# Channel sums of a scan: 128 equal columns of ones in place of one column

### Which function is being tuned?

```python
def _selective_scan(u, delta, Bm, Cm):
    decay = jnp.exp(-delta)
    inp = u * Bm
    def step(h, x):
        d, i, c = x
        h = h * d + i
        return (h, jnp.sum(h * c, axis=-1))     # over the 192 channels
    _, ys = jax.lax.scan(step, h0, xs)
    return ys.T[..., None]

def _block(x, ...):
    h = _layernorm(x, g, bt)
    uv = h @ Wi.T + bi
    u, v = uv[..., :D], uv[..., D:]
    uc = _dwconv_causal(u, cw, cb)
    delta = jax.nn.softplus(uc @ wd.T + bd_)
    Bm, Cm = uc @ wB.T + bB_, uc @ wC.T + bC_
    y = _selective_scan(uc, delta, Bm, Cm) * jax.nn.sigmoid(v)
    return x + (y @ wo.T + bo)
```

### What was edited?

The tile of ones gets 128 columns, and all of them are the moving operand of each sum. Each tile of tokens then fills 128 columns of the bank with 128 equal copies of its sum, and ScalarE reads every 128th column. Stationary operand, number of matmuls, waits and their order are as before.

```diff
+SUMW = 128
...
-        ones = sb("ones", [P, 2])
+        ones = sb("ones", [P, SUMW])
...
-                    ac.copy(y[:], MM[3][:, 0:TPC]).then_inc(s["ac_y"], 1)
+                    ac.copy(y[:], MM[3][:, 0:SUMW * TPC:SUMW]).then_inc(s["ac_y"], 1)
...
                     def sums(tiles):
                         for t in tiles:
                             for h in range(H2):
-                                r = pe.matmul(MM[3][:, t:t + 1], hc[0:PH[h], k % 2, h, t * P:(t + 1) * P], ones[0:PH[h], 0:1],
+                                r = pe.matmul(MM[3][:, SUMW * t:SUMW * (t + 1)], hc[0:PH[h], k % 2, h, t * P:(t + 1) * P], ones[0:PH[h], :],
                                               start=(h == 0), stop=(h == 1))
                         return r
```

### Where does the old version spend its time?

One profiled execution on the slowest core, in us unless ns is written; L12 is line 12 of the kernel. 1 busy time (PEld: TensorE's weight loads), 2 busy tenths in 40 slices (PEclk: granted clock), 3 DMA queues, 4 the chain that ended last, 5 costly groups with the idle time before them and its releaser, 6 DMA issues.

```text
span 701.8 us, 11800 instructions
## 1 busy us (share of the span) xinstructions
PE 627.6 (89%) x4212; PEld 542.8 (77%) x4212; DVE 449.4 (64%) x1067; ACT 373.5 (53%) x944; POOL 287.5 (41%) x286
## 2 busy tenths in 40 slices
PE   1468999999999999898888887988999999999997
PEld 1357877877888788787877787657777899999997
DVE  6698999898899888565866654455666233333334
ACT  1766765866676666256647787454655322222220
POOL 5886677667656666345644221121000011111110
PEclk9979999999999999798999999999999999999999
DMA  6600010002000000000002000254100599999973
GB/s 128 174 0 2 1 63 11 1 2 64 9 2 7 1 0 1 1 1 0 1 1 58 12 1 1 68 136 189 59 2 0 133 306 317 307 309 325 327 245 108
DMA packets 24066, 59.23 MB, mean 84 GB/s; under 512 B 5496, under 2 KB 13040, under 8 KB 24008
## 3 DMA queue, kind: packets, MB, share of 16 engines
q1 hardware_dynamic: 19616, 53.70, 23.9%
q0 software_dynamic: 4128, 4.57, 3.5%
q10 hardware_dynamic: 264, 0.20, 0.1%
HBM read 53.70 MB, written 1.57 MB: 79 GB/s over the span
## 4 chain that ended last, share of the span: by engine, by line
PE 61%; DVE 16%; ACT 9%; issue 6%; POOL 5%; DMA 2%; SPq 0%; ACTq 0%; DVEq 0%; POOLq 0%
PE mm L184 14%; PE mm L1784 8%; PE op L1802 7%; PE op L184 6%; PE mm L1790 5%; PE mm L949 4%; DVE uc L799 4%; ACT xn L395 2%; PE tp L896 2%; PE op L1770 2%; PE op L1772 2%; DVE YN L1530 1%; DVE hs L843 1%; DVE sl2T L1605 1%; PE mm L1698 1%
## 5 line engine op out<-in xcount | busy, mean ns | idle before, releaser
L1396 POOL DMA_DIRECT2D oall<-osb x30 | 20.8, 693 | 181.8 <-DVE osb L1618 181.8
L1626 DVE SCALAR_TENSOR_TENSOR ac<-mm,b1b,gl 128x128 f32<-128x128 f32 x128 | 36.0, 344 | 91.3 <-ACT gl L1493 91.3
L1493 ACT ACTIVATE gl<-mm,b1b 128x128 f32<-128x128 f32 x128 | 36.6, 368 | 97.6 <-PE mm L1790 97.6
L799 DVE SCALAR_TENSOR_TENSOR uc<-u,pc,uc 128x512 f32<-128x512 f32 (+1 forms) x96 | 76.3, 809 | 18.8 <-ACT uc L530 16.6
L184 PE MATMUL mm<-uchi,whi_z 128*128 128x512 f32 (+1 forms) x160 | 66.7, 417 | 3.0 <-ACT dec L569 3.0
L395 ACT ACTIVATE xn<-X,nb,rs 128x192 f32<-128x192 f32 x80 | 37.3, 538 | 58.7 <-POOL nb L268 58.7
L184 PE MATMUL mm<-uchi,wlo_z 128*128 128x512 f32 (+1 forms) x160 | 64.1, 401 | 0.0
L1784 PE MATMUL mm<-sl2T,w1b 128*128 128x128 f32 x512 | 62.5, 275 | 0.0
L1784 PEld LDWEIGHTS mm<-sl2T,w1b 128*128 128x128 f32 x512 | 61.2, 192 | 0.2
L306 POOL TENSOR_TENSOR sglo<-sig,sghi 128x512 fp32r<-128x512 f32 x16 | 24.1, 1508 | 65.8 <-ACT sghi L545 65.7
L1802 PE MATMUL op<-w2b,ac 128*128 128x192 f32 x256 | 50.2, 339 | 0.2 <-DVE ac L1626 0.2
(11 more groups left out here) (287 smaller groups left out, 1705.3 us busy)
## 6 DMA issues: line engine op xcount, KB each, us to landing
w1b<-w SPq DMA_DIRECT2D x32, 768.0 KB, 8.4
w2b<-w SPq DMA_DIRECT2D x32, 384.0 KB, 4.6
wsl<-wsl SPq DMA_DIRECT2D x8, 576.0 KB
b2b<-b SPq DMA_DIRECT2D x32, 96.0 KB, 6.4
oall<-osb POOLq DMA_DIRECT2D x30, 96.0 KB, 7.2
wst_z<-wz SPq DMA_DIRECT2D x4, 576.0 KB, 4.9
wst_u<-wu SPq DMA_DIRECT2D x4, 384.0 KB, 3.7
out<-X SPq DMA_DIRECT2D x8, 192.0 KB, 2.3
```

The source lines that it names most:

```text
L799: dv.scalar_tensor_tensor(out=o, in0=u[r, p, h, :, k:k + S], scalar=pc[r, l, h, W1 + k - 1:W1 + k], in1=o, op0=ALU.mult, op1=ALU.add).then ...
L1493: ac.activation(gl[:, n % 2, c, :], MM[2 * (n % 2) + 1][:, c * P:(c + 1) * P], ACT.Gelu_apprx_tanh, bias=b1b[:, k, HID // P + c:HID // P + ...
L1626: dv.scalar_tensor_tensor(out=ac2[:, n % 2, c, :], in0=MM[2 * (n % 2)][:, c * P:(c + 1) * P], scalar=b1b[:, k, c:c + 1], in1=gl[:, n % 2, ...
```

### What were the times without the change?

| | |
|---|---|
| time, median of 3 | 705.6 us (702.92 to 707.56) |
| profiled execution: time, span | 703.5 us, 701.8 us |
| TensorE matmul busy, share of the span | 627.6 us, 89% |
| TensorE weight load busy | 542.8 us, 77% |
| VectorE busy | 449.4 us, 64% |
| ScalarE busy | 373.5 us, 53% |
| GpSimd busy | 287.5 us, 41% |
| matmuls of the sums (L949), 256 instructions | 40.2 us busy, 252 ns mean of one |
| their weight loads | 40.3 us busy, 193 ns mean of one |

### What was predicted before the run?

TensorE was taken as the tower's tightest engine, VectorE nearly as full. Groups at 1.17 against 1.16 us add under 0.4 us, waiting to copy y at most 0.8 us: 706.3 us, 700.5 to 713 in 8 of 10 cases.

### What happened to the run time?

Run time went up by 1.5%.

The kernel with 128 columns took 714.56 us (median of 4, 712.34 to 718.49), the kernel before 704.89 us on the same chip: ratio 1.0146, 95% interval 1.011 to 1.0182. It is slower by about 10 us, 1.5%, outside the forecast range. Executions over 1.5% above the fastest of their kernel are left out of every ratio and median here; only the run with 64 columns had any, three of ten at 714.4 to 716.4 us.

The account below looks back on a forecast made before the run.

Parts of the forecast that it names:

- naive gain of 8.4 us: Sums in the tower: 0.033 us saved per one-column matmul, eight per group, 32 groups; the prediction did not believe it.
- the extra: Sums' one-column group: time above the 0.112 us pace, put down to three row-count changes of about 0.09 us each.
- strongest rival: Sums' row-count changes: load waits for the whole stream, 13 us, path keeps about 11, 717 us; slower by over 1%: 0.14.

### Why was the prediction wrong?

The forecast was no change, 706.3 us, between 700.5 and 713; measured were 714.56 us beside 704.89 us.

**The main cause.** The sums alternate between stationary operands of 128 and of 64 rows. At each change the next weight load does not go ahead of the running matmul: it waits until the moving columns ahead have streamed. With 128 columns that wait is about 0.1 us longer than with one, at four changes in each of 32 groups: 13.8 us more on TensorE, of which the kernel kept 9.7 (714.56 against 704.89 us). Eight matmul instructions, the sums of two tiles of tokens, took 1.16 us with one column, 1.37 with 64 and 1.59 with 128. With the same 128-column sums in another order, so that half the changes remain, they took 1.20 us and the kernel was back at the time before (ratio 0.9978, 0.9956 to 1.0001). With the second part of the channels filled up from 64 to 128 rows with zeros, so that no row count changes, they took 0.83 us at 128 columns and 0.83 us at one: without a change of rows the width costs nothing.

The price of one change is (1.16 - 0.83) / 4 = 0.08 us behind one column and (1.59 - 0.83) / 4 = 0.19 us behind 128. From weight load to weight load it is 0.09 and 0.20 us: two instructions and a change take 0.31 and 0.41 to 0.42 us, two instructions without one 0.22. The 0.1 us between the two prices is the stream of one instruction of 128 columns, not of the two that lie ahead of a change.

The Trainium skill, TensorEngine Tiling (Array Packing), Key Properties, states that a change of tiling mode, not merely of the tile, drains TensorE. These prices agree with that if going from 128 to 64 rows is such a change of mode; no run here tests whether it is.

**What held.** TensorE's sums do stand on the path: a chain of waits that had them at 11.3% before has them at 18.3% after. Streaming 128 columns does hide where the rows stay equal. A naive gain of 8.4 us, read from the slower pace of one-column matmuls (0.145 us against 0.112), was rightly struck out: that pace comes from the changes of rows. With the strided copy, the wide tile of ones and the new addresses, but one moving column, the kernel took 704.52 us (ratio 1.0004, 0.9984 to 1.0025), so these cost nothing that shows.

**The step that failed.** The forecast put one change of row count at 0.09 us for 128 columns as well as for one, and so said that the extra "stays with 128 columns". The number came from the expert stage of the kernel before, where sixteen matmuls of 128 rows precede sixteen of 64: the time to the next line's start was 1.88 us where the pace gave 1.79. But that measures only what lies ahead of the boundary. The loads there, on PEld, show the whole of it:

```profile
562.50 0.19 PEld L1784 LDWEIGHTS mm<-sl2T,w1b 128*128 128x128 f32 x1
...
562.81 0.19 PEld L1790 LDWEIGHTS mm<-sl2T,w1b 64*128 64x128 f32 x2
```

From load to load it is 0.31 us, where loads otherwise follow each other at 0.11: the change costs 0.20 us with 128 columns, not 0.09. The missing half is the load itself. Elsewhere a load starts 0.1 us ahead of its matmul, under the matmul before; here the first 64-row matmul starts in the record with its load, at 562.81, so that the second half of the price falls into the next line's time. With 0.20 in place of 0.09 the sum would have been 0.11 x 4 x 32 = 14 us more on TensorE; measured are 13.8.

That the same 0.09 gave 1.17 us for eight one-column instructions, against 1.16 measured, was luck, and it hid the error: half the price of a change behind 128 columns happens to equal the whole price of one behind a single column (0.31 - 0.22 = 0.09).

**How much of it the path kept.** The forecast named this mechanism as its strongest rival, at 13 us, of which the path would keep 11, 717 us, and gave a time over 1% longer a chance of 0.14. The loop kept less, 8.5 of the 12.0 us of its first fourteen steps. Steps of 15.6 us, which TensorE had set, grew by the full 0.8 to 16.4; steps of 16.4 us stayed, since before the change they were held by a chain through ScalarE, VectorE and GpSimd without the sums, and had that much slack. Such a step of the kernel before, from 159.9 to 176.3 us, has this chain (L949 would be the sums):

```profile
by line: DVE uc L799 28.0%; POOL nb L268 11.6%; issue 11.3%; ACT xn L395 8.8%; DVE X L821 8.5%; PE mm L184 7.1%; PE tp L896 6.7%; POOL rs L266 6.1%; DVE hhi L604 4.2%; DVE hlo L604 4.1%; DVE st L592 3.2%; DVE mv L597 2.3%; POOL ve L263 1.5%
```

After the change TensorE sets nearly every step. The same ceiling shows from the other side: with the 64-row parts filled up to 128 rows TensorE needed less for the sums than before the change and the kernel was no faster (704.85 us, ratio 1.0027, 0.999 to 1.0064).

What stays open in part: with equal rows, fourteen steps took 227.4 us against 224.3 before, though TensorE had less to do. The chain then runs through VectorE and GpSimd, and one VectorE instruction on it is slower. These are the six that prepare the next layer's weights (`wlo_u`) between 62 and 290 us, two to a layer, before the change and then with equal rows (shortest, median and longest in ns):

```profile
L231 DVE SCALAR_TENSOR_TENSOR wlo_u<-wst_u,pc,whi_u x6: 605/614/635, 77.3 to 207.4; 128x384 fp32r<-128x384 f32 x6
...
L232 DVE SCALAR_TENSOR_TENSOR wlo_u<-wst_u,pc,whi_u x6: 602/1389/2193, 75.7 to 208.8; 128x384 fp32r<-128x384 f32 x6
```

The first of each layer takes about 2.18 us instead of 0.63; it now runs beside a GpSimd addition (to `X`) for about 1.8 us, where it had been 0.2. Three times 1.55 us would be enough for the 3.1, but no run sets the two apart, so that this cause is read from the trace and not shown.

### What carries over to other kernels?

Before a moving operand is widened or narrowed, look whether the row count of the stationary operand changes from one matmul to the next: between equal rows up to 128 fp32 columns were free here, where every matmul loads its own 128 stationary columns; at a change the cost grew with the columns (0.05 us more per change with 64 than with one, 0.1 us more with 128). Group the matmuls by row count, or fill the short ones up to the full rows with zeros, though here neither made the kernel faster than it was with one column; and judge the gain by which steps TensorE sets, as the rest has another owner. Price such a boundary from load to load on both of its sides, and not by the span of one line's matmuls.

### What did the runs show of the hardware that was not expected?

The granted clock falls to 0.5, the lower of the two levels (1.2 GHz), for stretches of some 3 to 14 us whose place differs from kernel to kernel. Windows of 4 us of the kernel before (its columns: the stretch, busy time of PE, PEld, DVE, ACT, POOL, then granted clock, DMA share, GB/s):

```profile
280.00:284.00 4.00, 2.94 (x13) 1.79 (x11) 3.93 (x7) 0.38 (x2) 3.67 (x6) 1.00 0.00 0
284.00:288.00 4.00, 2.29 (x16) 2.25 (x16) 2.15 (x4) 2.72 (x6) 2.93 (x2) 0.89 0.01 4
288.00:292.00 4.00, 4.00 (x20) 3.98 (x20) 0.43 (x1) 0.00 (x0) 0.00 (x0) 0.50 0.00 0
```

and of the kernel after, in the mixture stage:

```profile
492.00:496.00 4.00, 2.86 (x17) 2.45 (x18) 2.86 (x7) 2.09 (x10) 0.00 (x0) 0.84 1.01 404
496.00:500.00 4.00, 4.00 (x13) 2.34 (x13) 0.86 (x2) 3.06 (x17) 0.00 (x0) 0.50 0.54 222
500.00:504.00 4.00, 4.00 (x18) 3.45 (x18) 2.74 (x6) 0.59 (x1) 0.00 (x0) 0.50 0.00 0
504.00:508.00 4.00, 4.00 (x21) 3.78 (x20) 1.56 (x4) 0.69 (x2) 0.00 (x0) 0.50 0.00 0
```

Both times TensorE had idled for part of the time just ahead (busy 2.94 and 2.29 of 4 us, 2.86 of 4 us). That alone does not foretell a fall: from 320 to 328 us the kernel after was busy 2.81 and 2.93 of 4 us and kept its full clock. The kernel before kept its full clock from 484 to 500 us, and the 128 matmuls of one line of the mixture (L1725, L1726 after) spread over 51.9 us there and over 56.9 us after; in return the kernel before had a second low stretch between 316 and 328 us, which the one after did not have. The mean granted clock is 0.978 in both profiled executions, so that little of it is left in the difference. Executions of the kernel before on one chip went with their mean granted clock: 701.6 us on average at 0.985 (four executions), 704.2 us at 0.978 (thirteen), 709.2 us at 0.97 (one). Differences of half a per cent are therefore better read from the steps at full clock than from single times.
